# A graph layer on one core: the stages of a half behind the last scatter, with shorter lags between them

**Profile.** How to read it: one execution, slowest core, us unless ns; L and a number is a source line. 1 busy time by engine, 2 the same in 40 slices (tenths; PEclk the granted TensorE clock), 3 DMA queues, 4 the chain that set the end, 5 groups by cost and what they waited for, 6 DMA issues and landing times.

```text
span 4214.1 us, 86474 instructions
## 1 busy us (share of the span) xinstructions
PE 2943.5 (70%) x19960; PEld 2213.6 (53%) x19960; DVE 2484.8 (59%) x10168; ACT 1832.9 (43%) x5899; POOL 3051.1 (72%) x3143
## 2 busy tenths in 40 slices
PE   5676668876666666666666677778776777768746
PEld 3455446654444444444444466666665665556635
DVE  5466448853333333333333378888875777658876
ACT  4444443454444444444444444444444444443424
POOL 5777777777777777777777777777777777777720
PEclk8578558865555555555555588888877888768867
DMA  7899874311111111111111234333322333234333
GB/s 296 335 378 380 344 263 117 118 26 26 25 26 25 26 26 25 26 25 26 26 25 26 64 112 117 106 113 109 111 60 78 92 85 94 56 92 123 91 117 100
DMA packets 410045, 454.49 MB, mean 108 GB/s; under 512 B 65002, under 2 KB 381460, under 8 KB 409620
## 3 DMA queue, kind: packets, MB, share of 16 engines
q1 hardware_dynamic: 309876, 401.37, 29.0%
q0 software_dynamic: 100000, 51.40, 5.0%
HBM read 221.50 MB, written 231.02 MB: 107 GB/s over the span
## 4 chain that ended last, share of the span: by engine, by line
POOL 47%; issue 21%; DVE 12%; PE 10%; DMA 7%; ACT 1%; POOLq 1%; SPq 1%; DVEq 1%; ACTq 0%
POOL sorted_rows L439 47%; DVE peak_ps L801 4%; DMA sorted_rows<-edges,position 4%; PE misc_ps L531 3%; DVE raised L784 3%; DMA edges<-in_edge_attr 2%; PE start_ps L500 2%; PE place_ps L504 1%; DVE picked L730 1%; PE same_ps L473 1%; PE place_ps L506 1%; DVE hot_owner L721 1%; DVE raised L812 1%; ACT start_sb L615 1%; PE same_ps L476 1%
## 5 line engine op out<-in xcount | busy, mean ns | idle before, releaser
L439 POOL DMA_INDIRECT sorted_rows<-edges,position x3125 | 3042.3, 974 | 983.0 <-issue 968.7
L504 PE MATMUL place_ps<-start_sb,lent 98*128 98x128 bf16 x3125 | 857.2, 274 | 979.4 <-DVE rank_f L730 978.0
L615 ACT ACTIVATE start_sb<-start_ps 98x128 bf16<-98x128 f32 x3125 | 867.5, 278 | 1207.9 <-PE place_ps L506 586.5
L730 DVE CUSTOM_DVE_ANT_0 picked<-place_ps,hot_owner 128x128 bf16<-128x128 f32 x3125 | 864.5, 290 | 407.9 <-PE place_ps L506 353.1
L500 PE MATMUL start_ps<-hot_owner,hot_block 128*98 128x128 bf16 x3125 | 942.7, 302 | 178.5 <-ACT start_sb L615 134.9
L504 PEld LDWEIGHTS place_ps<-start_sb,lent 98*128 98x128 bf16 x3125 | 391.1, 125 | 1075.4 <-DVE rank_f L730 1056.9
L506 PE MATMUL place_ps<-hot_owner,lent 128*128 128x128 bf16 x3125 | 870.7, 279 | 0.0
L500 PEld LDWEIGHTS start_ps<-hot_owner,hot_block 128*98 128x98 bf16 x3125 | 469.9, 150 | 756.9 <-ACT start_sb L615 639.9
L742 DVE SCALAR_TENSOR_TENSOR position<-rank_c,src_f 128x5 int32<-128x5 f32 x625 | 104.3, 167 | 1188.3 <-DMA sorted_rows<-edges,position 1148.7
L476 PE MATMUL same_ps<-lent 98*128 98x128 bf16 x3125 | 702.4, 283 | 0.0
L636 ACT ACTIVATE lent<-hot_t_ps 98x256 bf16<-98x256 bf16 x625 | 239.6, 383 | 1027.5 <-PE hot_t_ps L460 1025.0
(11 more groups left out here) (80 smaller groups left out, 1725.5 us busy)
## 6 DMA issues: line engine op xcount, KB each, us to landing
sorted_rows<-zeros SPq DMA_DIRECT2D x110, 1568.0 KB, 17.3
win<-sorted_rows SPq DMA_DIRECT2D x56, 1344.0 KB
edges<-in_edge_attr SPq DMA_DIRECT2D x625, 80.0 KB
sorted_rows<-edges,position POOLq DMA_INDIRECT x3125
win<-sorted_rows SPq DMA_DIRECT2D x28, 1008.0 KB
win<-sorted_rows SPq DMA_DIRECT2D x14, 1680.0 KB
win<-sorted_rows SPq DMA_DIRECT2D x14, 1568.0 KB
win<-sorted_rows SPq DMA_DIRECT2D x14, 896.0 KB
```

The lines of the kernel that those rows point to most:

```text
L439: nc.gpsimd.indirect_dma_start(out=rows[:, :], out_offset=bass.IndirectOffsetOnAxis(ap=position[:, t:t + 1], axis=0), in_=edges[:, k, j * ...
L504: nc.tensor.matmul(place_slot(j), hot_block_t[:, slot, j * P:(j + 1) * P], start_sb[:, j, :], start=True, stop=False)
L615: nc.scalar.activation(start_sb[:, j, :], start_ps[0:BLOCKS, 0:P], ACT.Copy)\
L730: nc.vector.tensor_tensor_reduce(out=picked[:, j, :], in0=place_slot(j), in1=hot_owner[:, t, :], scale=1.0, scalar=0.0, op0=ALU.mult, op1= ...
```

**Timings so far.**

| what | us |
|---|---|
| median of 3 runs (lowest, highest) | 4207.56 (4206.01, 4213.95) |
| the profiled execution | 4215.91 |
| its span in the trace | 4214.1 |
| busy: PE, DVE, ACT, POOL | 2943.5, 2484.8, 1832.9, 3051.1 |

**Reference program.**

```python
row = edge_index[0]                       # src, not sorted
seg_sum = segment_sum(edge_attr, row, N)  # 12500 x 32
seg_max = segment_max(edge_attr, row, N)
cnt = segment_sum(ones, row, N)
seg_mean = seg_sum / maximum(cnt, 1.0)
seg_max = where(cnt > 0, seg_max, 0.0)
h = concatenate([seg_sum, seg_max, seg_mean, u[batch]], axis=1)   # 97 columns
out = x + (relu(h @ W1 + b1) @ W2 + b2)   # 128 hidden, 64 out; all fp32
```

**Modification.** Only the drain is touched. On DVE a step f is now: `raise_last(f)` (`paired`, one mask of all 12 planes in an area of `peak_ps` of its half's own, one raise of 2688 values), `add_out(f-2)`, and `take_max(f)`, in which `sum_half(f)` stands behind the first fold: the sum of the same half, not of the one before. `unit_step` counts five instructions a half, not eight. On PE step f is `sum_last(f)`, then all of half f-1: transposes, `sum_hidden`, `sum_out`. On ACT step f is all of half f: `concatenate`, `copy_cat`, `make_hidden`; `concatenate` waits for the sum alone first (`half_summed`), writes sum and mean, then waits for the peak (`half_peaked`) and writes it. On SP `store(f-5)` stands behind `load_last(f)`.

```diff
-    LAG_OUT = 4
+    LAG_OUT = 2
+    LAG_STORE = 5
...
-    last_steps = 4 + len(levels(depth[LAST]))
+    last_steps = 1 + len(levels(depth[LAST]))
...
+        last_masks = [peak_ps[:, h * 128:h * 128 + depth[LAST] * SLOTS] for h in range(2)]
...
-                for f in range(HALVES + LAG_OUT + 2):
+                for f in range(HALVES + LAG_STORE):
                     if f < HALVES:
                         load_last(f)
-                    if f >= LAG_OUT + 2:
-                        store(f - LAG_OUT - 2)
+                    if f >= LAG_STORE:
+                        store(f - LAG_STORE)
...
-                for f in range(HALVES + 3):
-                    for lag, work in ((0, sum_last), (1, transpose_cat), (2, sum_hidden), (3, sum_out)):
-                        if 0 <= f - lag < HALVES:
-                            work(f - lag)
+                for f in range(HALVES + 1):
+                    if f < HALVES:
+                        sum_last(f)
+                    if f > 0:
+                        transpose_cat(f - 1)
+                        sum_hidden(f - 1)
+                        sum_out(f - 1)
...
                 def concatenate(f):
-                    act.wait_ge(half_reduced, q * HALVES + (f + 1))
+                    h = f % 2
+                    act.wait_ge(half_summed, q * HALVES + (f + 1))
                     if f >= 2:
                         act.wait_ge(cat_transposed, q * (2 * HALVES) + (2 * f - 2))
-                    h = f % 2
                     nc.scalar.activation(cat[:, h, :, 0:FEAT], run_sum[:, f * SLOTS:(f + 1) * SLOTS, :], ACT.Copy)
                     for b in range(SLOTS):
                         at = f * SLOTS + b
-                        nc.scalar.activation(cat[:, h, b, FEAT:2 * FEAT], run_max[:, at, :], ACT.Copy,
-                                             scale=nonempty[:, at:at + 1])
-                        last = nc.scalar.activation(cat[:, h, b, 2 * FEAT:CAT], run_sum[:, at, :], ACT.Copy,
-                                                    scale=per_count[:, at:at + 1])
+                        nc.scalar.activation(cat[:, h, b, 2 * FEAT:CAT], run_sum[:, at, :], ACT.Copy,
+                                             scale=per_count[:, at:at + 1])
+                    act.wait_ge(half_peaked, q * HALVES + (f + 1))
+                    for b in range(SLOTS):
+                        at = f * SLOTS + b
+                        last = nc.scalar.activation(cat[:, h, b, FEAT:2 * FEAT], run_max[:, at, :], ACT.Copy,
+                                                    scale=nonempty[:, at:at + 1])
                     last.then_inc(cat_ready, 1)
...
-                for f in range(HALVES + 2):
-                    for lag, work in ((0, concatenate), (1, copy_cat), (2, make_hidden)):
-                        if 0 <= f - lag < HALVES:
-                            work(f - lag)
+                for f in range(HALVES):
+                    concatenate(f)
+                    copy_cat(f)
+                    make_hidden(f)
...
-                def take_max(h, col, steps):
-                    left, done = depth[LAST], 3
+                def take_max(f, steps):
+                    h, col = f % 2, f * SLOTS
+                    left, done = depth[LAST], 1
                     for folded, kept in levels(depth[LAST]):
                         nc.vector.tensor_tensor(raised[:, h, 0:folded, :], raised[:, h, 0:folded, :],
                                                 raised[:, h, left - folded:left, :], ALU.max).then_inc(unit_step, 1)
+                        if left == depth[LAST]:
+                            sum_half(f)
                         done += 1
                         dve.wait_ge(unit_step, steps + done)
                         left = kept
...
+                    mask = last_masks[h].rearrange("p (r b) -> p r b", b=SLOTS)
+                    nc.vector.tensor_tensor(mask, left_t[:, f * SLOTS:(f + 1) * SLOTS].unsqueeze(1)
+                                            .to_broadcast([P, depth[LAST], SLOTS]),
+                                            iota_f[:, 0:depth[LAST]].unsqueeze(2).to_broadcast([P, depth[LAST], SLOTS]),
+                                            ALU.is_le).then_inc(unit_step, 1)
+                    dve.wait_ge(unit_step, q * STEPS + (step_base[LAST] + f * last_steps) + 1)
+                    nc.vector.scalar_tensor_tensor(
+                        raised[:, h, 0:depth[LAST], :].rearrange("p r (b f) -> p r b f", f=FEAT),
+                        mask.unsqueeze(3).to_broadcast([P, depth[LAST], SLOTS, FEAT]), -FLT_MAX,
+                        win[:, h, 0:depth[LAST], :].rearrange("p r (b f) -> p r b f", f=FEAT), ALU.mult, ALU.add)\
+                        .then_inc(win_raised, 1)
...
                 for f in range(HALVES + LAG_OUT):
                     if f < HALVES:
-                        reduce_last(f)
-                    if 1 <= f <= HALVES:
-                        half_reduced_at(f - 1)
+                        raise_last(f)
                     if f >= LAG_OUT:
                         add_out(f - LAG_OUT)
+                    if f < HALVES:
+                        dve.wait_ge(win_raised, q * (PAIRS * 2) + (pair_base[LAST] * 2 + f + 3))
+                        take_max(f, q * STEPS + (step_base[LAST] + f * last_steps))
```

More of the change, by code:

```diff
@@ L176, in build @@
         assert -(-DEPTH // 2) * SLOTS <= BANK_COLS - 2 * COLS
+        last_masks = [peak_ps[:, h * 128:h * 128 + depth[LAST] * SLOTS] for h in range(2)]
+        assert depth[LAST] * SLOTS <= 128
         most_ps = misc_ps[0:1, 128:128 + P]
@@ L219, in build @@
         x_biased = sem("x_biased")
-        half_reduced = sem("half_reduced")
+        half_summed = sem("half_summed")
+        half_peaked = sem("half_peaked")
         cat_ready = sem("cat_ready")
@@ L882, in _ @@
                 dve.wait_ge(x_biased, q + 1)
[L884 to L900, removed]
                 def add_out(f):
@@ L909, in add_out, with sum_half, raise_last @@
                         .then_inc(out_added, 1)
+                def sum_half(f):
+                    p = q * PAIRS + (pair_base[LAST] + f // 2)
+                    fold_sum(p, f % 2, f * SLOTS, last_sums[f % 2]).then_inc(half_summed, 1)
+                    dve.sem_inc(sum_folded, 1)
+                def raise_last(f):
+                    h = f % 2
+                    p = q * PAIRS + (pair_base[LAST] + f // 2)
+                    dve.wait_ge(win_loaded[h], p * 16 + 16)
+                    if f >= 2:
+                        dve.wait_ge(unit_summed, p * 2 + (h + 1))
+                    nc.vector.tensor_tensor(paired[:, h, :, :], win[:, h, 0:HALF_LAST, :],
+                                            win[:, h, HALF_LAST:2 * HALF_LAST, :], ALU.add).then_inc(pairs_added, 1)
+                    mask = last_masks[h].rearrange("p (r b) -> p r b", b=SLOTS)
[9 more added lines that the diff above has]
+                        .then_inc(win_raised, 1)
                 for f in range(HALVES + LAG_OUT):
                     if f < HALVES:
-                        reduce_last(f)
-                    if 1 <= f <= HALVES:
-                        half_reduced_at(f - 1)
+                        raise_last(f)
                     if f >= LAG_OUT:
                         add_out(f - LAG_OUT)
+                    if f < HALVES:
+                        dve.wait_ge(win_raised, q * (PAIRS * 2) + (pair_base[LAST] * 2 + f + 3))
+                        take_max(f, q * STEPS + (step_base[LAST] + f * last_steps))
                 for k in range(LATE):
```

2 lines of the change are left out of this document (1 added, 1 removed).

**Predicted.** DVE was taken to bound the drain: 14 steps of 9.0 us less 0.53 twice (124.9), waits 2.5, end 9.5, a gain of 23.6 us from the median 4207.56 to 4184 us; range 4175 to 4196.

**Outcome.** The edit saved 0.59% of the run time.

| | before | after |
|---|---|---|
| median of 4 runs each (lowest, highest), us | 4207.09 (4206.01, 4213.95) | 4182.07 (4180.10, 4186.07) |
| ratio of the medians, 95% interval | | 0.9941 (0.9928 to 0.9953) |
| profiled execution; its span | 4215.91; 4214.1 | 4180.1; 4178.3 |
| drain: first `paired` to the end of the last `add_out` | 160.62 | 135.78 |
| of it up to the end of the last `run_max` | 137.83 | 125.15 |

The kernel is 25.0 us faster; a time of 4184 us was forecast. The drain is 24.84 us shorter, so the gain of the medians lies in it. The two profiled executions lie 35.8 us apart, since their drains also start 11 us apart (4042.81 and 4031.85).

The account below looks back on a forecast made before the run.

Parts of the forecast that it names:

- The bound: In the drain of 160.6 us: DVE is the bound, a step without a wait taking 9.60 us.
- the rival that had it so: Drain bound by its loads, so only the end shortens: 4192 to 4200 us; no separate chance given.
- The merge, 0.40 a step: DVE's step: one mask and one raise in place of two, 3.67 to 3.27 us, saving 0.40 a step.
- The new places of `sum_half` and `add_out`: DVE's step: each fills a place where DVE waited for its own last result, some 0.1 us each.
- New waits, 2.5 us: DVE waiting for PE in the drain's steps when PE's clock is low: 2.5 us, ends 0 and 12.
- this slack: The two steps of slack of `add_out`, taken to absorb some of 4 us of PE's lateness, leaving 2.5.
- The end, 9.5 us between 7.5 and 10.3: Behind the last `run_max`: 7.5 us with PE at 2.4 GHz, 10.3 at the other level; 9.5 taken.
- The sum: Whole drain: steps 124.9, waits 2.5, end 9.5; last `add_out` ends at 4179.8, not 4203.4, gain 23.6 us.
- PE as the bound: Rival: PE's step about 10 us, loss 12, gain 8 to 17, time 4191 to 4199; chance 0.15.
- PE at 1.2 GHz: Rival: PE at 1.2 GHz throughout, its step 12.3 us; about 15 us slower, 4222; chance of slower 0.03.
- Each wait lets the clock fall: Claim on PE in the rival of PE as the bound: blocks begin at the lower level, PE's step about 10.
- ACT, loads and stores at nothing: ACT's order and SP's loads and stores in the drain: no added time; loads have 13.3 us against 6.52.

Follow-up runs that it names:

- experiment 1: Changed kernel with mask and raise again in two parts of six planes each; median 4186.80 us, ratio 0.9956, drain 140.79.
- experiment 4: Changed kernel without mask and raise, so its result is not the layer's; median 4162.42 us, ratio 0.9899, drain 116.74.
- experiment 9: Changed kernel plus three matmuls, all masks and eleven halves' bias behind the last scatter, the other three's in the drain's first step; median 4171.28 us, ratio 0.9914.
- experiments 2: Changed kernel with DVE's part kept, but PE, ACT, `add_out` and the store with the lags of before; median 4188.29 us, ratio 0.9959, drain 139.77.
- 3: Kernel before with only the order of PE and ACT changed, `add_out` three steps back, `concatenate` not split; median 4200.09 us, ratio 0.9988, drain 155.43.
- 5: Changed kernel with the six matmuls of `sum_last` issued twice for each half; median 4201.52 us, ratio 0.9970, drain 149.30.
- experiments 7: Changed kernel with three added matmuls in PE's idle time before the last half; median 4187.12 us, ratio 0.9934, drain 134.33.
- 8: Changed kernel plus three matmuls, all masks and eleven halves' bias behind the last scatter, the last three halves' bias ahead; median 4180.85 us, ratio 0.9916, drain 131.60.
- experiments 6: Changed kernel with the addition of `b2` to `x_sb` moved behind the last scatter; median 4184.26 us, ratio 0.9927.

**Why the prediction was right.**

- **The bound.** Right: by the traces and the medians the gain of 25 us lies in the drain, and DVE bounds its steps. The loads did not bound it, against the rival that had it so: DVE waited for `win` once, ahead of the first step.
- **The merge, 0.40 a step.** Right: the raise took 2.957 us (2.96 put) and the mask 0.25, and a step with two raises is 0.39 longer (experiment 1). The new places of `sum_half` and `add_out`, put at 0.2 a step, gave the rest of the way from 9.60 to 8.97 (9.0 put).
- **New waits, 2.5 us.** Mis-sized: 0.26 in the first step and none later. The step that failed is to take what a block of PE lasts beyond DVE's step for a wait of DVE. The blocks themselves came as put: 7.25 us at full clock (experiment 4; 7.1 put), and two of 10.0 (10.5 put, in two of nine steps). But the 1.0 us too much only delays the next block, which then starts without a wait and at full clock and is 1.7 us shorter than a step; `add_out`, two steps behind, never saw it. The prediction let this slack take 1.5 of 4 us, and it took all.
- **The end, 9.5 us between 7.5 and 10.3.** Mis-sized by 1.1: 10.63. PE's last half ran at 1.2 GHz throughout, so the upper bound was the one that came, plus 0.3. The clock was priced right: 8.0 us of PE's work against 5.1 at full clock is 2.9, with 2.8 put. Without it the end would be some 7.8 (an estimate, 10.63 less 2.87), near the 7.5 put; the 8.28 of experiment 9 has 0.5 more, because ACT's copies of the peak began 0.86 us behind the last `run_max` there, not 0.33. One part was read too short: all of `sum_out` stands on the path (1.75, where 0.6 of Relu and 0.7 were put). And the end before had five `add_out`s, not four.
- **The sum.** The two errors, 2.2 too much and 1.1 too little, cancel by half: the drain was put at 137.0 and measured 135.78. That it came so near is in part luck.
- **The shares.** 10.3 in the steps and 13.3 behind them were put; 12.68 and 12.16 were measured, which is the same two errors. Of the 23.4 us that `add_out` waited before, 6.1 lay in the steps and 17.3 behind the last `run_max`. So of the 12.68, 6.1 are waits that are gone, 5.1 are the merge, and 1.5 the rest of DVE's order.
- **Which part carries the gain.** The prediction took the changed order as one. By experiments 2 and 3, DVE's part (with the split `concatenate`) alone takes the drain to 139.77, and the order on PE and ACT alone to 155.43, of 160.62. Either takes the waits out of the steps. The shorter lags that the change is named for are worth 4.0 us on top of DVE's part.
- **PE as the bound.** Not so: by experiments 4 and 5 its step is 7.25 at full clock and would have to pass 8.97. *PE at 1.2 GHz* did not come either, at a mean of 0.92 in the steps. The mechanism behind both rivals was there: after waits of 1.51 us three of four blocks began slow. "Each wait lets the clock fall" was too much: the fourth began at full clock (2.53). The Trainium skill ("TensorE: Matmul & The Clock Gate", section "HAM oscillation — how this bites in real kernels") tells of bursts parted by waits that each begin at half clock; the trace agrees for three of these four. In the steps each block came back to full clock, so it cost 0.26 us there and about 2.9 us (8.0 less 5.1) at the end.
- **ACT, loads and stores at nothing.** Right: PE waited for `concatenate` only in the last half, where DVE's last fold was the cause. In experiments 7 and 8, behind a slow last `sum_last`, ACT came to the last half 1.5 and 2.0 us later.

Open: why one wait of 1.51 us is followed by a fast `sum_last` and another by a slow one. The length of the wait alone does not tell: before the change, PE came out of 3.79 us at a granted clock of 1.00 (transposes of 0.97 at 4155.27) and was at 0.50 later in the same block (`sum_out` of 3.09 at 4158.50). Keeping PE busy in every step was not tried, nor the fold of the sum without the rest of DVE's part.

**What to carry to other kernels.**

Where engines with hand-written orders hand halves on, look first at the order of the bounding engine: here its part alone brought 20.9 of the 24.8 us, and the shorter lags of the others shortened what is left behind the last step only together with it. Cost an engine's block at its slow clock against its slack over two steps, not one: here a block that came late had no wait before the next, which was fast. Behind the last step there is no slack, so there the slow clock counted in full.

**What the runs showed of the hardware.**

An indirect DMA that POOL issues took 7.07 us instead of 0.96 while DVE ran one addition of 6.67 us with both inputs in SBUF, and ended 0.84 us behind it; with the addition moved away the longest one took 1.63 (experiments 6 and 9). The Trainium skill ("SBUF — State Buffer", section "Who interferes with whom") states that a DVE instruction with two SBUF inputs contends with a GpSimd instruction that reads SBUF. The times agree with that; that it is the port, and not something else the two share, no run here shows. These rows lie in a phase that the change leaves alone, and by the traces some 5 of the 11.4 us that experiment 9 gains come from there.

Three matmuls of zeros, 1.67 us of work that nobody reads, put in PE's idle time of 1.88 us, made the 8.0 us behind it 5.1, at a granted clock of 1.00 in place of 0.50 (experiments 7 and 9).
